# An output projection in three rounded products instead of one float32 product

### Which function is being tuned?

```python
x = x + _L1_attn_ref(_layernorm(x), W_qkv, b_qkv, W_out, b_out)
# in it, per sequence, H = 16 heads of D = 64:
qkv = x @ W_qkv + b_qkv                       # 128 -> 3072
k = k + pos_enc
scores = einsum('bqhd,bkhd->bhqk', q, k) / 8
attn = softmax(scores)
out = einsum('bhqk,bkhd->bqhd', attn, v).reshape(b, s, 1024)
return out @ W_out + b_out                    # 1024 -> 128: the projection that changes
x = x + 0.5 * _L1_ffn_ref(_layernorm(x), weight, alpha, bias)   # ternary layer, then the store
```

### Which lines change?

- `W_out` is split once into a float32r high part (ACT) and a rest (GpSimd). For quads 0 to 14 the divided output is split in the same manner: ACT copies it to `o_hi`, GpSimd subtracts to `o_lo`, two steps each per quad. The projection becomes three float32r products, high by high, high by rest and rest by high, so 12 matmuls for a quad instead of 8. Quad 15 stays with the float32 product.
- The rows of three biases are loaded after the attention's weights instead of ahead of them.
- At the end quad 15 takes its denominators in another bank and ahead of its weighted values, its two blocks of tokens are projected into two banks and added one by one, and the last sequence's reciprocal deviation is a square root on ACT and a reciprocal on DVE instead of two steps on GpSimd.
- All order tables are new, and there are 19 warm-up transposes instead of 16.

The diff, the tables cut to their last lines:

```diff
--- before.py
+++ after.py
@@ -36,7 +36,7 @@
 ATTN0_SCALE = float(1.0 / np.sqrt(8.0).astype(np.float32))
 ATTN1_SCALE = float(1.0 / np.sqrt(D))
 EPS = 1e-5
-WARM_UP, KEEP_WARM = 16, 8
+WARM_UP, KEEP_WARM = 19, 8
 AWAY = 3
 SLOTS = 4
 EXP_SLOTS = 4
...
-    n31.max0 n30.turn m13.project n31.max1 n30.scores0 m14.weigh0 m14.den n31.turn n30.scores1 m14.weigh1
-    n31.scores0 n31.scores1 b2.turn m14.project m15.weigh0 m15.den m15.weigh1 b2.project m15.project b3.turn
-    b3.project
...
+    n30.scores0 n30.scores1 m13.project n31.turn m14.weigh0 m14.den n31.scores0 n31.scores1 m14.weigh1 b2.turn
+    m15.den m15.weigh0 m15.weigh1 m14.project b2.project m15.project b3.turn b3.project
...
-    n25.turned n24.exp1 n30.split_keys n25.exp0 n26.turned n30.split_queries n25.exp1 n26.exp0 n26.exp1 n27.turned
-    b3.values2 n27.exp0 n31.split_queries n31.split_keys n28.turned n27.exp1 n28.exp0 b3.values3 n29.turned
-    n28.exp1 n29.exp0 n29.exp1 n30.turned n30.exp0 n31.turned n30.exp1 n31.exp0 n31.exp1 b2.turned b3.turned
...
+    n28.exp0 b3.values2 n28.exp1 n29.turned n29.exp0 m13.high0 m13.high1 n30.turned n29.exp1 b3.values3 n30.exp0
+    n30.exp1 n31.turned n31.exp0 n31.exp1 m14.high0 m14.high1 b3.roots b2.turned b3.turned b3.root
...
-    n22.sum0 n22.sum1 n23.sum0 n23.sum1 n24.sum0 n29.rest n30.rest n24.sum1 n25.sum0 n25.sum1 n26.sum0 n26.sum1
-    n27.sum0 b2.deviation n31.rest n27.sum1 n28.sum0 n28.sum1 n29.sum0 n29.sum1 n30.sum0 n30.sum1 b2.bias
-    b3.deviation
...
+    n25.sum0 n25.sum1 n26.sum0 n26.sum1 n27.sum0 n31.rest m12.low0 m12.low1 b2.deviation n27.sum1 n28.sum0
+    n28.sum1 m13.low0 m13.low1 n29.sum0 n29.sum1 n30.sum0 n30.sum1 m14.low0 m14.low1 b2.bias
...
@@ -229,6 +234,7 @@
         moments = sb("moments", [P, NB, J, 2])
         var_eps, rstd = sb("var_eps", [P, NB, J]), sb("rstd", [P, NB, J])
         minus_half = sb("minus_half", [P, J])
+        eps, root = sb("eps", [P, 1]), sb("root", [P, J])
 
         w_raw = sb("w_raw", [P, 8, P])
         FR, FK, FV, WQ, WK, WV, WP, TW = range(8)
...
@@ -257,6 +263,7 @@
 
         w1_hi, w1_lo = sb("w1_hi", [P, 3, HD], F32R), sb("w1_lo", [P, 3, HD], F32R)
         wout = sb("wout", [P, PAIRS, C])
+        wout_hi, wout_lo = sb("wout_hi", [P, PAIRS, C], F32R), sb("wout_lo", [P, PAIRS, C], F32R)
         bqkv = sb("bqkv", [P, 3, PAIRS])
         bqk = bqkv[:, 0:2]
         pos = sb("pos", [P, S])
@@ -276,6 +283,7 @@
         den_turned, inverse = sb("den_turned", [P, S]), sb("inverse", [P, S // Q4])
         share1 = sb("share1", [P, 2, S])
         o_T = sb("o_T", [P, 2, 2, S])
+        o_hi, o_lo = sb("o_hi", [P, 2, 2, S], F32R), sb("o_lo", [P, 2, 2, S], F32R)
 
         w1_raw = sb("w1_raw", [P, 4 * HD])
         p1 = w1_raw[:, :].rearrange("p (s h c q) -> p s h c q", s=EXP_SLOTS, h=2, c=J)
...
@@ -319,10 +327,10 @@
             sp.dma_start(w_raw[:, TW, :], w_tern).then_inc(u["tern_w_loaded"], 16)
             sp.dma_start(alpha_b[:, :], alpha.rearrange("(o c) -> o c", o=1).to_broadcast([P, 1])
                          ).then_inc(u["tern_w_loaded"], 16)
+            sp.dma_start(w1_raw[:, 0:3 * HD], W_qkv1[:, :]).then_inc(u["attn1_w_loaded"], 16)
             for row, b in ((bproj_b, b_proj0), (btern_b, bias_tern), (bout_b, b_out1)):
                 sp.dma_start(row[:, :], b.rearrange("(o c) -> o c", o=1).to_broadcast([P, C])
                              ).then_inc(u["bias_loaded"], 16)
-            sp.dma_start(w1_raw[:, 0:3 * HD], W_qkv1[:, :]).then_inc(u["attn1_w_loaded"], 16)
             sp.dma_start(bqkv_rows[0:2 * PAIRS, :], b_qkv1[0:2 * HD].rearrange("(r c) -> r c", c=P)
                          ).then_inc(u["attn1_b_loaded"], 16)
             values_bias = b_qkv1[2 * HD:3 * HD].rearrange("(m g f d) -> f m g d", g=4, f=2, d=Q4)
@@ -349,6 +357,7 @@
                                pattern=[[-1, P]], channel_multiplier=1).then_inc(u["consts_ready"], 1)
             pool.memset(ones[:, :], 1.0).then_inc(u["consts_ready"], 1)
             pool.memset(minus_half[:, :], -0.5).then_inc(u["consts_ready"], 1)
+            pool.memset(eps[:, :], EPS).then_inc(u["consts_ready"], 1)
             pool.memset(xT[:, :, 0:1], 0.0).then_inc(u["consts_ready"], 1)
 
         def zeros_pool(par):
@@ -480,6 +489,21 @@
                 cols, (hi, lo) = w1_piece(i)
                 eng.wait_ge(u["w1_hi"], i + 1)
                 eng.tensor_tensor(lo, w1_raw[:, cols], hi.bitcast(F32), ALU.subtract).then_inc(u["w1_lo"], 1)
+            return run
+
+        def wout_hi_act(f):
+            def run(act):
+                act.wait_ge(u["attn1_b_loaded"], 16 * N_ATTN1_B)
+                cols = slice(f * QUADS, (f + 1) * QUADS)
+                act.copy(wout_hi[:, cols, :], wout[:, cols, :]).then_inc(u["wout_hi"], 1)
+            return run
+
+        def wout_lo_pool(f):
+            def run(pool):
+                pool.wait_ge(u["wout_hi"], f + 1)
+                cols = slice(f * QUADS, (f + 1) * QUADS)
+                pool.tensor_tensor(wout_lo[:, cols, :], wout[:, cols, :], wout_hi[:, cols, :].bitcast(F32),
+                                   ALU.subtract).then_inc(u["wout_lo"], 1)
             return run
 
         def bqkv_pe(pe):
...
@@ -862,10 +886,10 @@
             return banks[S_BANK[1] if t.last and f else O_BANK][:, f * S:(f + 1) * S]
 
         def den_bank(t):
-            return banks[MISC if t.m < EARLY_QUADS else LATE_BANK][:, 0:S]
-
-        def out_bank(t):
-            return halves(MISC if t.m < EARLY_QUADS else LATE_BANK)
+            return banks[MISC if t.m < EARLY_QUADS else K_BANK if t.last else LATE_BANK][:, 0:S]
+
+        def out_bank(t, j):
+            return halves(MISC if t.m < EARLY_QUADS else Q_BANK if t.last and j else LATE_BANK)
 
         def tile_rows(g):
             return slice(g * Q4, (g + 1) * Q4)
@@ -976,6 +1000,8 @@
                     wait_misc_drained(eng, f"m{t.m}.den")
                 elif t.m == EARLY_QUADS:
                     eng.wait_ge(s_e["x_lo_ready"], NB)
+                elif t.last:
+                    eng.wait_ge(q["k_sum_ready"], NB * PAIRS)
                 else:
                     eng.wait_ge(q["x_added"], t.m)
                 out = den_bank(t)
@@ -999,14 +1025,31 @@
 
                 if t.m < EARLY_QUADS:
                     wait_misc_drained(eng, f"m{t.m}.project")
+                elif t.last:
+                    eng.wait_ge(q["x_added"], t.m)
+                    eng.wait_ge(q["q_lo_ready"], NB * PAIRS)
                 else:
                     eng.wait_ge(q["den_turned"], t.m + 1)
+                if not t.last:
+                    if t.m == 0:
+                        eng.wait_ge(u["wout_lo"], 2)
+                    eng.wait_ge(q["o_lo_ready"], 2 * (t.m + 1))
+                    for j in range(J):
+                        for f in range(2):
+                            toks, w = slice(j * P, (j + 1) * P), f * QUADS + t.i
+                            hi, lo = o_hi[:, t.slot, f, toks], o_lo[:, t.slot, f, toks]
+                            out = out_bank(t, j)[:, j, :]
+                            eng.matmul(out, hi, wout_hi[:, w, :], start=(f == 0), stop=False)
+                            eng.matmul(out, hi, wout_lo[:, w, :], start=False, stop=False)
+                            mm = eng.matmul(out, lo, wout_hi[:, w, :], start=False, stop=(f == 1))
+                    mm.then_inc(q["out_ready"], 1)
+                    return
                 eng.wait_ge(q["o_ready"], 2 * (t.m + 1))
                 for j in range(J):
                     for f in range(2):
-                        mm = eng.matmul(out_bank(t)[:, j, :], o_T[:, t.slot, f, j * P:(j + 1) * P],
+                        mm = eng.matmul(out_bank(t, j)[:, j, :], o_T[:, t.slot, f, j * P:(j + 1) * P],
                                         wout[:, f * QUADS + t.i, :], start=(f == 0), stop=(f == 1))
-                mm.then_inc(q["out_ready"], 1)
+                    mm.then_inc(q["out_ready"], 1)
 
             def values(b, part):
                 wait_misc_drained(eng, f"b{b}.values{part}")
...
@@ -1031,7 +1074,7 @@
 
                     for _ in range(KEEP_WARM):
                         eng.transpose(banks[S_BANK[0]][:, 0:P], ident[:, :], ident[:, :])
-                eng.wait_ge(q["x_added"], QUADS * (b + 1))
+                eng.wait_ge(q["x_added"], QUADS * (b + 1) + (J - 1 if b == NB - 1 else 0))
                 turn_x(eng, b, halves(MISC)).then_inc(t_f["t_ready"], 1)
 
             def tern_project(b):
@@ -1120,7 +1163,19 @@
                 elif step == "turned":
                     eng.wait_ge(t_f["t_ready"], b + 1)
                     eng.copy(xT[:, b, 1:1 + S], banks[MISC][:, 0:S]).then_inc(t_f["xT_ready"], 1)
-            return dict(n=pair, b=batch)
+                elif step == "roots":
+                    eng.wait_ge(q["exp_ready"], 2 * NB * PAIRS)
+                    eng.activation(root[:, 0:1], eps[:, :], ACT.Sqrt).then_inc(q["roots_loaded"], 1)
+                elif step == "root":
```

(114 more changed lines are left out.)

130 lines of the change are left out of this document (47 added, 83 removed).

### What did one profiled run look like?

One profiled execution on the slowest core, in us unless ns is written; L12 is line 12 of the kernel. 1 busy time (PEld: TensorE's weight loads), 2 busy tenths in 40 slices (PEclk: granted clock), 3 DMA queues, 4 the chain that ended last, 5 costly groups with the idle time before them and its releaser, 6 DMA issues.

```text
span 216.2 us, 6993 instructions; the slowest of 8 cores (212.4 to 216.2 us)
## 1 busy us (share of the span) xinstructions
PE 200.6 (93%) x1810; PEld 168.5 (78%) x1810; DVE 154.1 (71%) x432; ACT 121.8 (56%) x300; POOL 108.8 (50%) x173
## 2 busy tenths in 40 slices
PE   6799699979998999999999999999998999999972
PEld 5688599868987978978688797979778797777751
DVE  3777556889895898767986885776857576755443
ACT  4463675655667954786475682837655555554400
POOL 6384235545725873776462756251975253543202
PEclk9999889999999999999999999999999999999999
DMA  3559200001999969696866986567568777560000
GB/s 94 123 100 294 40 2 0 5 0 45 228 221 211 231 140 231 168 207 158 220 150 165 228 187 162 136 156 172 125 160 217 201 169 186 147 147 2 5 20 31
DMA packets 18722, 29.63 MB, mean 137 GB/s; under 512 B 2666, under 2 KB 14460, under 8 KB 18556
## 3 DMA queue, kind: packets, MB, share of 16 engines
q1 hardware_dynamic: 18536, 29.12, 56.8%
q10 hardware_dynamic: 148, 0.07, 0.2%
HBM read 3.49 MB, written 0.52 MB: 19 GB/s over the span
## 4 chain that ended last, share of the span: by engine, by line
PE 65%; SPq 10%; DMA 8%; DVE 6%; issue 6%; POOL 2%; ACT 1%; DVEq 1%; POOLq 0%; ACTq 0%
PE bank L969 12%; PE bank L928 8%; PE bank L954 7%; PE bank L1007 7%; PE bank L955 7%; DMA qk_parts<-halves_of 5%; PE bank L985 3%; PE bank L912 3%; PE bank L913 3%; PE bank L914 3%; DMA wout<-in_L_attn_W_out 3%; SPq L330 3%; PE bank L940 2%; SPq L336 2%; PE bank L1024 2%
## 5 line engine op out<-in xcount | busy, mean ns | idle before, releaser
L1201 POOL TENSOR_TENSOR key_sums<-w_raw 128x256 f32<-128x256 f32 x62 | 44.6, 733 | 36.0 <-ACT w_raw L1087 35.4
L1131 DVE TENSOR_REDUCE nm<-bank 128x2 fp32r<-128x512 f32 x64 | 44.0, 688 | 19.0 <-PE bank L928 14.9
L1087 ACT ACTIVATE w_raw<-bank 128x512 f32<-128x512 f32 x64 | 36.9, 593 | 30.1 <-PE bank L955 29.6
L1195 POOL TENSOR_TENSOR halves_of<-k_sum,halves_of 128x256 fp32r<-128x256 f32 x32 | 23.4, 736 | 29.6 <-ACT halves_of L1102 29.4
L954 PE MATMUL bank<-qk_parts 128*128 128x256 f32 x128 | 34.0, 294 | 0.1
L969 PE MATMUL bank<-w_raw,v 128*32 128x256 f32 x512 | 32.2, 381 | 0.4 <-ACT w_raw L1087 0.3
L955 PE MATMUL bank<-qk_parts 128*128 128x256 f32 x128 | 32.4, 282 | 0.0
L1095 ACT CAST qk_parts<-bank 1x256 fp32r<-1x256 f32 x64 | 23.2, 362 | 12.5 <-PE bank L940 11.1
L928 PE MATMUL bank<-qk_parts 128*128 128x256 f32 x128 | 28.3, 303 | 1.6 <-DMA qk_parts<-halves_of 1.2
L954 PEld LDWEIGHTS bank<-qk_parts 128*128 128x128 f32 x128 | 24.2, 189 | 3.1 <-issue 2.7
L969 PEld LDWEIGHTS bank<-w_raw,v 128*32 128x32 f32 x512 | 16.7, 110 | 10.6 <-issue 0.6
(11 more groups left out here) (146 smaller groups left out, 410.5 us busy)
## 6 DMA issues: line engine op xcount, KB each, us to landing
qk_parts<-halves_of SPq DMA_DIRECT2D x64, 256.0 KB, 3.9
qk_parts<-halves_of SPq DMA_DIRECT2D x64, 128.0 KB, 3.2
w_raw<-in_L_attn_W_qkv SPq DMA_DIRECT2D x1, 1536.0 KB, 15.8
wout<-in_L_attn_W_out SPq DMA_DIRECT2D x8, 64.0 KB
out<-x SPq DMA_DIRECT2D x4, 128.0 KB, 2.6
x<-in_x SPq DMA_DIRECT2D x1, 384.0 KB, 5.3
w_raw<-in_L_attn_w_qkv SPq DMA_DIRECT2D x1, 192.0 KB, 4.4
x<-in_x SPq DMA_DIRECT2D x1, 128.0 KB, 2.2
```

The costliest lines, as they stand in the source:

```text
L1087: eng.activation(p1[:, t.exp_at, par, :, :], halves(S_BANK[par], S), ACT.Exp, scale=ATTN1_SCALE).then_inc(q["exp_ready"], 1)
L1131: eng.tensor_reduce(nm1[:, t.slot, :, M_ROW[par]], halves(MAX_BANK, S), AX_X, ALU.max, negate=True).then_inc(q["max_ready"], 1)
L1195: eng.tensor_tensor(k_lo[:, t.at], k_sum[:, t.slot, :], k_hi[:, t.at].bitcast(F32), ALU.subtract).then_inc(q["k_lo_ready"], 1)
L1201: eng.tensor_tensor(key_sums[:, t.n // 2 % 2, 2 * (t.n % 2) + par, :], p1[:, t.exp_at, par, 0, :], p1[:, t.exp_at, par, 1, :], ALU.add).th ...
```

### How fast was the old version?

| | |
|---|---|
| median of 3 runs | 216.72 us (216.64 to 218.25) |
| the profiled execution: its time, its span on the slowest core | 217.72 us, 216.2 us |
| spans of the 8 cores | 212.4 to 216.2 us |
| PE matmul busy | 200.6 us (93%), 1810 instructions |
| PE weight load busy | 168.5 us (78%) |
| DVE busy | 154.1 us (71%) |
| ACT busy | 121.8 us (56%) |
| POOL busy | 108.8 us (50%) |
| the output projection (L1007) on PE | 17.2 us, 128 matmuls and 128 weight loads |
| share of PE in the chain that ended last | 65% |

### Did it help?

Run time went up by 3.5%.

The changed kernel takes 224.13 us (median of 4 runs, 223.42 to 226.36) where the kernel before takes 216.82 us (median of 4 runs on the same chip). The ratio is 1.0347, 95% interval 1.0301 to 1.0394: the change makes the kernel slower by 3.5%.

A forecast was written before the change was run, and what follows sets the result against it. The prediction took PE to bound the kernel from about 60 to 205 us; 216.7 + 6.6 (projection) - 1.0 (denominators) - 1.0 (deviation and blocks) - 2.3 (order) = 219.0 us, range 211.5 to 222.5 us.

The forecast's parts named there:

- The pace: PE's projection: each rounded product takes the 0.11 us of its weight load, 12 making 1.33 us a quad against 0.89.
- The rival: PE's projection: weight loads hide, products every 0.06 us, minus 2.6 us, about 210 to 213 us; faster by over 1%: 0.33.
- No room on PE: PE from about 60 to 205 us: 20.00 of 20 us busy, so 0.44 us for each of 15 quads adds 6.6 us.
- The splits at no price: Output splits, about 11 us on ACT and 22 us on GpSimd, fit into free room there and cost nothing.
- The denominators of quad 15 ahead of its weighted values: At the end: quad 15's denominators no longer stand behind 16 matmuls of weighted values (1.07 us), minus 1.0 us.
- The last deviation by a square root on ACT, and quad 15's projection in two blocks: At the end: two GpSimd steps (0.46 and 0.72 us) leave and the projection is split by blocks, minus 1.0 us.
- The new order: On PE: the new order may fill some gaps, minus 2.3 us.

### Why was the prediction right in its direction and wrong in its size?

I forecast 219.0 us, slower by over 1% with a chance of 0.48; measured were 224.13 us, above my range of 211.5 to 222.5 us. The main cause of the slowdown is the one that I named: 12 matmuls instead of 8 for each of 15 quads, each paced by a weight load of 0.11 us, on an engine that is full. With only those four more matmuls put into the kernel before, it took 223.4 us against 216.3 us; with the float32 product put back into the changed kernel and all else kept, it took 216.5 us, against the same 216.3 us. What failed is what I counted on the other side: 4.3 us of gain for the new order and the end, of which 0.8 us were there, and nothing for the splits, which cost 1.3 us.

- The pace. I expected each rounded product to take the 0.11 us of its weight load, and the projection of a quad 1.33 us against 0.89 us. Right: the starts are 0.11 us apart, and a projection costs 1.34 us with what it leaves to the product behind it. With half of the output columns left out the starts stayed 0.11 us apart, so it is the load. The Trainium skill, in "TensorE: Matmul & The Clock Gate", section "LDWEIGHTS (loading the stationary operand)", gives the time of a load as its columns over 1.2 in ns, by which 128 columns take an estimated 107 ns; the trace agrees, with starts 0.11 us apart. The Trainium skill's section "Back-to-back issue gap", on the same page, gives about 81 ns for a pair of load and matmul at 128 columns; these runs show 0.11 us for rounded weights, and the measurement decides.
- The rival, rounded products every 0.06 us and a time of 210 to 213 us. 0.06 us is the streaming time, and the trace shows it for the first product of those projections that stand behind products of 256 columns. For the others it did not come.
- No room on PE, so plus 6.6 us for the 15 quads. Right in the changed kernel, where leaving the four matmuls away gave back 6.8 us. In the kernel before, adding four cost 5.1 us by the median of the cores.
- The splits at no price, since ACT and GpSimd had 8 and 9 us of 20 free. Wrong by a small term: with the float32 product, the kernel with splits has a core median of 213.7 us and the one without them 212.4 us, so 1.3 us, all of it between the first and the last of the attention's scores, where PE is full. Room in the sum of busy time is not room at each moment: the splits stand in the order of ACT and GpSimd ahead of work that PE waits for, and lengthen the way from the division to the projection. That is argued from the order; which of the two costs more was not tested.
- The denominators of quad 15 ahead of its weighted values, minus 1.0 us. They come 1.1 us earlier, and nothing is left of it. Quad 15's projection starts 6.8 us behind the last scores in both kernels, since quad 14's projection now runs behind the weighted values and its sum is waited for. I followed the term that had moved and not the other inputs of the step that it feeds. With quad 14's projection as a float32 product in the same place it starts 6.5 us behind the last scores, so its rounded products take some 0.4 us there. Moving quad 14's projection ahead on PE alone did not help (14.0 us from the last scores to the end, against 13.4 us), because DVE's order held its sum back.
- The last deviation by a square root on ACT, and quad 15's projection in two blocks, minus 1.0 us. From quad 15's projection to the end it is 7.0 us before and 6.6 us after, minus 0.4 us.
- The new order, minus 2.3 us. This is the step that failed most, and it rested on no row. With float32 products and without splits, what is left of the change is its tables, its bias rows and its end, and that kernel's ratio to the one before is 0.9962 with an interval of 0.9905 to 1.0018: 0.8 us faster, 2.1 us at the most, where I had counted 4.3 us for order and end together. In its profile the stretch from the first to the last scores is 1.1 us shorter, but the first scores come 0.75 us later, so the order itself brought some 0.4 us; the other 0.8 us of the profile are the end.

Taken apart in steps, each as a ratio to the kernel before: tables, bias rows and end 0.9962, with the splits 1.0035 (plus 0.7%, 1.6 us), with the three products 1.0347 (plus 3.1%, 6.8 us).

### What carries over to other kernels?

Price a product by the longer of two times: streaming its columns and loading its weights. Three rounded products in place of a float32 product need enough columns behind each load to hide it. Here, at 128 weight columns and 128 streamed ones, the 12 instructions cost 1.34 us against 0.89 us for 8. With the operands exchanged, 256 columns a load, the same products took 6 times 0.12 us and the whole kernel 9 us less; that kernel left out turning the result back, which would have to be paid from this. When a step at the end of a chain is made earlier, look at every other input of the next step, in each engine's order, before the gain is counted; and don't count a gain for a new order without a gap in the trace that it would fill.

### What did the runs show of the hardware that was not expected?

- A load of 128 rounded weight columns takes as long as one of float32 weights, 191 to 192 ns in the records, and leaves 0.11 us between starts. It hides under 256 streamed columns of the matmul before, where starts are 0.12 us apart, and not under 128 (0.06 us) or 64 (0.03 us).
- A float32 product of 128 columns, two instructions at 0.11 us, costs as much as two rounded products of 128 columns, one instruction each. So three rounded products in its place cost half as much again (1.34 against 0.89 us for a quad).
- The square root at the end brings a table load of 1.28 us on ACT; nothing in the chain of core 6, the core of this line, waits for it.

```profile
208.63 1.28 ACT L1168 ACT_TABLE_LOAD   x1
```
